# A residual kernel with conditioned weights: one in-place ring of 20 slots, additions on VectorE alone, and half of the first loads issued by ScalarE

## The chip, the cores and the metric

The kernel runs on one core of a Trainium2 chip. The metric is the device time of one execution in microseconds. A profiled execution gives the trace; its span runs from the first to the last instruction, and its own time is a little longer.

## The reference

For each of the 128 batches, a small network turns an embedding of 128 numbers into eight mixing weights; these mix eight 64x64 matrices and eight biases into the batch's own matrix and bias; that matrix is applied to the batch's x, and x is added.

```
h    = gelu(cond @ W0 + b0);  h = gelu(h @ W1 + b1)         # cond: 128 x 128, exact gelu
att  = softmax(h @ W2 + b2)                                  # 128 x 8
agg_w = einsum('bk,koi->boi', att, weight[..., 0])           # 128 x 64 x 64
agg_b = att @ bias_k                                         # 128 x 64
out  = x + einsum('boi,bih->boh', agg_w, x) + agg_b[..., None]   # x: 128 x 64 x 1024, float32
```

x and out have 33.55 MB each, all else together 0.34 MB. Every byte of x is read once and every byte of out written once.

## The kernel before

**Two stages.** The first stage makes the 128 matrices. cond, W0, b0, W1, b1, W2, b2, the eight matrices (wsets) and the biases are loaded by nine small DMAs that ScalarE issues (lines 138 to 147). TensorE, ScalarE (two Gelus, L150 and L152, and an Exp, L155) and VectorE compute att one after the other. TensorE turns att (L263), VectorE multiplies it into att_blocks (L213) and copies its turned form att_t (L218). The function mix (L269, L274), called with u = 0 and u = 1, then mixes the eight matrices into four PSUM banks each time; the identity is added there too, so that the addition of x is part of the matrix. The biases are mixed by two matmuls (L288) that stand between mix(0) and mix(1), and VectorE copies them to bias_mixed (L223). VectorE copies the low halves of the banks into blocks (L231, 16 copies) and ScalarE the high halves (L162, 16 copies).

**The main loop** runs over 32 quads of four batches. A quad is one tile of 128 partitions x 2 x 1024 numbers, 1 MB. SP loads it into a slot of ring_in (L121, 12 slots); TensorE multiplies it (L304: 8 matmuls in the program, two instructions each in the trace, 16 per quad) into two half banks of PSUM, r = 0 and r = 1; VectorE adds the bias to half 0 (L239) and ScalarE to half 1 (L170), both into a slot of ring_out (7 slots); ScalarE then issues the store of the quad (L174). PSUM holds two quads, so the matmuls of quad g wait for the additions of quad g - 2.

**Order and queues.** Every engine has its own program, in the order in which it is written; semaphores link them. SP issues only the loads of x. A load into a used slot of ring_in waits until the matmuls that read it are done (multiplied[1]). ScalarE's program is: nine small loads, Gelu, Gelu, Exp, 16 copies, then for each quad the addition and the store. A slot of ring_out is written again once its last store has landed (stored). In the trace the transfers that SP issued are queue q1, those that ScalarE issued are queue q10.

Of the kernel before, what the change touches and what calls it, by code (L numbers as in the profile page):

```python
# [5 lines left out]
def cond_resid_kernel(nc, x, cond, w0, b0, w1, b1, w2, b2, weight, bias_k, out):  # L6

    fp32 = mybir.dt.float32
    ALU = mybir.AluOpType
    ACT = mybir.ActivationFunctionType  # L10
    AX = mybir.AxisListType

    B, C, H = x.shape
    K = weight.shape[0]
    P = 2 * C
    PAIRS = B // 2
    BANK = 512
# [3 lines left out]
    T = P // Q  # L21
    QUADS = B // T
    TW = 2 * H
    IN_SLOTS = 12
    OUT_SLOTS = 7
    TR = 4
    TG = P // TR // K
    assert B == P == cond.shape[1] == w0.shape[1] == w1.shape[1]
# [4 lines left out]
    x_quads = x.rearrange("(g c s) i h -> g (s i) c h", c=2, s=2)  # L33
    out_quads = out.rearrange("(g t) (q r) h -> g (t q) (r h)", t=T, r=2)

    ctx = ExitStack()
    with ctx:
        def sb(name, shape):
            return ctx.enter_context(nc.sbuf_tensor(name, shape, fp32))

        def sem(name):
            return ctx.enter_context(nc.semaphore(name))

        ring_in = sb("ring_in", [P, IN_SLOTS, 2, H])
        ring_out = sb("ring_out", [P, OUT_SLOTS, 2, H])
        blocks = sb("blocks", [P, PAIRS, 2, P // 2])
        wsets = sb("wsets", [P, 2, P])
        att_blocks = sb("att_blocks", [P, TG, 2, PAIRS])
# [20 lines left out]
        att_t = sb("att_t", [K, B])  # L69
        bias_sets = sb("bias_sets", [K, C])  # L70
        bias_wide = sb("bias_wide", [K, 2, T, Q])
        bias_mixed = sb("bias_mixed", [P, 2, QUADS])
# [7 lines left out]
        bias_ps = bank(7, 2 * B).rearrange("p (r b) -> p r b", r=2)  # L80

        cond_in, w0_in, w1_in, w2_in = sem("cond_in"), sem("w0_in"), sem("w1_in"), sem("w2_in")
        wsets_in, bias_sets_in = sem("wsets_in"), sem("bias_sets_in")
        x_in = [sem(f"x_in{k}") for k in range(IN_SLOTS)]
        stored = [sem(f"stored{k}") for k in range(OUT_SLOTS)]
        identity_zeroed, identity_ready = sem("identity_zeroed"), sem("identity_ready")
        unfold_zeroed, unfold_ready = sem("unfold_zeroed"), sem("unfold_ready")
        ones_ready, blocks_zeroed = sem("ones_ready"), sem("blocks_zeroed")
# [6 lines left out]
        bias_widened, bias_summed, bias_ready = sem("bias_widened"), sem("bias_summed"), sem("bias_ready")  # L95
        bank_mixed = sem("bank_mixed")
        copied_low, copied_high = sem("copied_low"), sem("copied_high")
        multiplied = [sem(f"multiplied{r}") for r in range(2)]
        added = [sem(f"added{r}") for r in range(2)]

        block = ctx.enter_context(nc.Block())

# [10 lines left out]
        def out_bank(g, r):  # L113
            return psum[:, ((g % 2) * 2 + r) * H:((g % 2) * 2 + r + 1) * H]

        @block.sync
        def _(sp):
            for g in range(QUADS):
                if g >= IN_SLOTS:
                    sp.wait_ge(multiplied[1], g - IN_SLOTS + 1)  # L120
                sp.dma_start(ring_in[:, g % IN_SLOTS, :, :], x_quads[g]).then_inc(x_in[g % IN_SLOTS], 16)  # L121

        @block.gpsimd
        def _(pool):
# [11 lines left out]
        @block.scalar  # L136
        def _(act):
            act.dma_start(cond_sb[:], cond).then_inc(cond_in, 16)  # L138
            act.dma_start(w0_sb[:], w0).then_inc(w0_in, 16)  # L139
            act.dma_start(b0_sb[:], b0.rearrange("(a p) -> a p", a=1)).then_inc(w0_in, 16)  # L140
            act.dma_start(w1_sb[:], w1).then_inc(w1_in, 16)
            act.dma_start(b1_sb[:], b1.rearrange("(a p) -> a p", a=1)).then_inc(w1_in, 16)
            act.dma_start(w2_sb[:], w2).then_inc(w2_in, 16)
            act.dma_start(b2_sb[:], b2.rearrange("(a k) -> a k", a=1)).then_inc(w2_in, 16)
            act.dma_start(wsets[:].rearrange("p u m -> p (u m)"),  # L145
                          weight.rearrange("k (g o) i a -> g k (o i a)", g=TR * TG)).then_inc(wsets_in, 16)
            act.dma_start(bias_sets[:], bias_k).then_inc(bias_sets_in, 16)

            act.wait_ge(h1_summed, 1)
            nc.scalar.activation(h1_t[:], h1_ps, ACT.Gelu).then_inc(h1_ready, 1)  # L150
            act.wait_ge(h2_summed, 1)
            nc.scalar.activation(h2_t[:], h2_ps, ACT.Gelu).then_inc(h2_ready, 1)  # L152

            act.wait_ge(max_ready, 1)
            nc.scalar.activation(exps[:], logits_ps, ACT.Exp, bias=neg_max[:],  # L155
                                 accum_out=exp_sum[:]).then_inc(exps_ready, 1)

            for u in range(2):
                for t in range(TR // 2, TR):
                    act.wait_ge(bank_mixed, u * TR + t + 1)  # L160
                    for to, source in block_quarters(t, u):
                        last = nc.scalar.copy(to, source)  # L162
                    last.then_inc(copied_high, 1)

            act.wait_ge(bias_ready, 1)
            for g in range(QUADS):
                act.wait_ge(multiplied[1], g + 1)
                if g >= OUT_SLOTS:
                    act.wait_ge(stored[g % OUT_SLOTS], 16 * (g // OUT_SLOTS))
                nc.scalar.activation(ring_out[:, g % OUT_SLOTS, 1, :], out_bank(g, 1), ACT.Identity,  # L170
                                     bias=bias_mixed[:, 1, g:g + 1]).then_inc(added[1], 1)
                act.wait_ge(added[0], g + 1)
                act.wait_ge(added[1], g + 1)
                act.dma_start(out_quads[g], ring_out[:, g % OUT_SLOTS, :, :].rearrange("p r h -> p (r h)")  # L174
                              ).then_inc(stored[g % OUT_SLOTS], 16)
            for k in range(OUT_SLOTS):
                act.wait_ge(stored[k], 16 * ((QUADS - 1 - k) // OUT_SLOTS + 1))

        @block.vector
        def _(dve):  # L180
# [15 lines left out]
            for r in range(2):  # L196
# [10 lines left out]
            nc.vector.tensor_scalar(att[:], exps[:].unsqueeze(1).to_broadcast([B, TR * TG, K]), inv_sum[:], None,  # L207
                                    ALU.mult).then_inc(att_ready, 1)

            dve.wait_ge(mask_ready, 1)  # L210
            dve.wait_ge(att_turned, 1)
            for s in range(2):
                last = nc.vector.tensor_tensor(  # L213
                    out=att_blocks[:, :, s, :],
                    in0=att_ps.rearrange("p (n s) -> p s n", s=2)[:, s:s + 1, :].to_broadcast([P, TG, PAIRS]),
                    in1=group_mask[:].unsqueeze(2).to_broadcast([P, TG, PAIRS]), op=ALU.mult)
            last.then_inc(att_blocked, 1)
            nc.vector.tensor_copy(att_t[:], att_ps[0:K, :]).then_inc(att_copied, 1)  # L218

            dve.wait_ge(bias_summed, 1)  # L220
            for t in range(T):
# [11 lines left out]

            dve.wait_ge(bias_ready, 1)
            for g in range(QUADS):
                dve.wait_ge(multiplied[0], g + 1)
                if g >= OUT_SLOTS:
                    dve.wait_ge(stored[g % OUT_SLOTS], 16 * (g // OUT_SLOTS))
                nc.vector.tensor_scalar(ring_out[:, g % OUT_SLOTS, 0, :], out_bank(g, 0), bias_mixed[:, 0, g:g + 1],  # L239
                                        None, ALU.add).then_inc(added[0], 1)  # L240

        @block.tensor
        def _(pe):
# [18 lines left out]
            pe.wait_ge(att_ready, 1)  # L262
            nc.tensor.transpose(att_ps, att[:].rearrange("b g k -> b (g k)"), identity[:]).then_inc(att_turned, 1)  # L263

            def mix(u):

                for t in range(TR):
                    rows = slice(t * Q, (t + 1) * Q)
                    nc.tensor.matmul(bank(2 * t + u, BANK), wsets[rows, u, :],  # L269
                                     att_blocks[rows, :, :, :].rearrange("p g s n -> p (g s n)"),  # L270
                                     start=True, stop=False)
                for t in range(TR):
                    rows = slice(t * Q, (t + 1) * Q)
                    nc.tensor.matmul(bank(2 * t + u, BANK).rearrange("p (g b) -> p g b", g=TG),  # L274
                                     unfold[rows, :, :, :].rearrange("p r q a -> p (r q a)"),
                                     eyes[rows, t * 2 * TG:(t + 1) * 2 * TG].rearrange("p (g u) -> p u g", u=2)
                                     [:, u, :].unsqueeze(2).to_broadcast([Q, TG, B]),
                                     start=False, stop=True).then_inc(bank_mixed, 1)
# [2 lines left out]
            pe.wait_ge(unfold_ready, 1)  # L281
            pe.wait_ge(att_blocked, 1)
            mix(0)

            pe.wait_ge(att_copied, 1)
            pe.wait_ge(bias_widened, 1)
            for r in range(2):
                last = nc.tensor.matmul(bias_ps[:, r, :], bias_wide[:, r, :, :].rearrange("k t q -> k (t q)"), att_t[:],  # L288
                                        start=True, stop=True)
            last.then_inc(bias_summed, 1)  # L290
            pe.wait_ge(bias_ready, 1)
            mix(1)

# [1 line left out]
            pe.wait_ge(copied_low, TR)  # L295
            pe.wait_ge(copied_high, TR)
            for g in range(QUADS):
                pe.wait_ge(x_in[g % IN_SLOTS], 16 * (g // IN_SLOTS + 1))
                for r in range(2):
                    if g >= 2:  # L300
                        pe.wait_ge(added[r], g - 1)
                    for b in range(HB):
                        for c in range(2):
                            last = nc.tensor.matmul(out_bank(g, r)[c * C:(c + 1) * C, b * BANK:(b + 1) * BANK],  # L304
                                                    blocks[:, 2 * g + c, r, :],
                                                    ring_in[:, g % IN_SLOTS, c, b * BANK:(b + 1) * BANK],
                                                    start=True, stop=True)
                    last.then_inc(multiplied[r], 1)


# [22 lines left out]
```

## Time and profile before

| | |
|---|---|
| median of 3 runs | 173.85 us (173.72 to 174.1) |
| profiled execution: its own time | 174.84 us |
| profiled execution: span | 173.0 us |
| mean granted TensorE clock | 0.95 |
| TensorE matmul busy | 131.3 us (76%) |
| VectorE busy | 57.1 us (33%) |
| ScalarE busy | 48.4 us (28%) |
| read and written in HBM | 33.89 MB and 33.55 MB, mean 390 GB/s |
| chain that ended last | DMA 52%, TensorE 34%, VectorE 7% |

The page cuts the span into 40 slices of 4.325 us. "PEclk" and the column of that name in the windows are the TensorE clock that was granted, as a share of full speed. The busy times overlap, as the engines work side by side. A DMA has a moment of issue (the duration of the issuing instruction is the issuer's own time) and, later, one of landing, when its semaphore is full.

### The profile page before, as it was taken

The numbers are of one execution on the slowest core, as the hardware profiler recorded it, in microseconds if no ns is written. First come the engines' busy times: TensorE is split into PE (matmuls) and PEld (weight loads), VectorE is DVE, ScalarE is ACT, GpSimd is POOL, SyncE is SP. The second block draws the span as 40 slices with busy tenths as digits, with TensorE's granted clock in tenths as the row PEclk, the third lists the DMA queues.
The fourth block names the chain that finished last, engine by engine and source line by source line (L and its number), as shares of the span: only waits on it lengthen the run. The fifth ranks groups of instructions, "written<-read, shape, count | busy, mean of one in ns | idle before, by whom it ended". The sixth has DMA issues, their size and how long they took to land.

```text
span 173.0 us, 1478 instructions
## 1 busy us (share of the span) xinstructions
PE 131.3 (76%) x562; PEld 45.8 (26%) x562; DVE 57.1 (33%) x66; ACT 48.4 (28%) x54; POOL 7.9 (5%) x9
## 2 busy tenths in 40 slices
PE   0282980599999999999999997478297987269760
PEld 0151420133333333333333321112022222013210
DVE  1704099323532353244224422022022322022220
ACT  0240289122234223422332243010202231221320
POOL 8900000000000000000000000000000000000000
PEclk9999999579999999999999999879969999999995
DMA  5999999909999999999999999999999999999965
GB/s 162 408 370 409 409 409 409 401 15 351 347 423 425 425 422 429 417 427 419 428 421 424 424 423 425 425 424 429 420 423 419 424 420 422 425 425 425 397 263 242
DMA packets 14060, 67.53 MB, mean 390 GB/s; under 512 B 1252, under 2 KB 1766, under 8 KB 9958
## 3 DMA queue, kind: packets, MB, share of 16 engines
q1 hardware_dynamic: 8704, 33.56, 48.7%
q10 hardware_dynamic: 5350, 33.89, 46.8%
q8 instruction: 4, 0.07, 0.1%
q14 instruction: 2, 0.02, 0.0%
HBM read 33.89 MB, written 33.55 MB: 390 GB/s over the span
## 4 chain that ended last, share of the span: by engine, by line
DMA 52%; PE 34%; DVE 7%; ACTq 2%; ACT 1%; issue 1%; SPq 0%; DVEq 0%
DMA ring_in<-in_x_dram 47%; PE psum L304 31%; DVE blocks L231 5%; DMA bias_sets<-in_L_cond_bias_k_dram 5%; PE psum L269 1%; PE psum L274 1%; ACT ring_out L170 1%; DVE bias_mixed L223 1%; PE psum L288 0%; DVE att_blocks L213 0%; ACTq L145 0%; ACTq L140 0%; ACTq L139 0%; PE psum L263 0%; ACTq L138 0%
## 5 line engine op out<-in xcount | busy, mean ns | idle before, releaser
L304 PE MATMUL psum<-ring_in,blocks 128*64 128x512 f32 x512 | 117.8, 618 | 23.3 <-DMA ring_in<-in_x_dram 17.3
L239 DVE TENSOR_SCALAR ring_out<-psum,bias_mixed 128x1024 f32<-128x1024 f32 x32 | 41.1, 1283 | 93.9 <-PE psum L304 93.9
L304 PEld LDWEIGHTS psum<-ring_in,blocks 128*64 128x64 f32 x512 | 38.8, 142 | 103.0 <-issue 76.2
L170 ACT ACTIVATE ring_out<-psum,bias_mixed 128x1024 f32<-128x1024 f32 x32 | 35.6, 1113 | 101.8 <-PE psum L304 101.8
L162 ACT COPY blocks<-psum 64x256 f32<-64x256 f32 x16 | 9.3, 581 | 7.0 <-PE psum L274 6.8
L231 DVE COPY blocks<-psum 64x256 f32<-64x256 f32 x16 | 9.3, 583 | 0.3
L134 POOL MEMSET blocks<- 64x4096 f32 x2 | 7.0, 3506 | 0.1
L269 PE MATMUL psum<-att_blocks,wsets 32*128 32x512 f32 x16 | 4.2, 1135 | 2.0 <-DVE bias_mixed L223 1.0
L246 PE MATMUL psum<-identity,cond_sb 128*128 128x128 f32 x1 | 0.5, 474 | 5.0 <-DMA cond_sb<-in_cond_dram 5.0
L274 PE MATMUL psum<-eyes,unfold 32*128 32x512 f32 x16 | 3.9, 1056 | 0.0
L193 DVE COPY unfold<-eyes 128x32 f32<-128x32 f32 x2 | 3.1, 3054 | 0.0
L250 PE MATMUL psum<-ones,b_sb 1*128 1x128 f32 x2 | 0.8, 496 | 2.6 <-DMA b_sb<-in_L_cond_b_dram 2.6
L150 ACT ACT_TABLE_LOAD x1 | 1.3, 1283 | 5.1 <-issue 5.1
L223 DVE COPY bias_mixed<-psum 32x64 f32<-32x64 f32 x4 | 0.9, 220 | 4.6 <-PE psum L288 4.6
L263 PE MATMUL psum<-identity,att 128*128 128x128 f32 x1 | 0.5, 476 | 2.2 <-DVE att L207 2.2
L197 DVE COPY bias_wide<-bias_sets 8x128 f32<-8x128 f32 x2 | 0.3, 210 | 5.1 <-DMA bias_sets<-in_L_cond_bias_k_dram 5.1
L274 PEld LDWEIGHTS psum<-eyes,unfold 32*128 32x128 f32 x16 | 1.5, 332 | 1.9 <-issue 1.9
L269 PEld LDWEIGHTS psum<-att_blocks,wsets 32*128 32x128 f32 x16 | 1.1, 307 | 2.6 <-DVE bias_mixed L223 1.3
L246 PEld LDWEIGHTS psum<-identity,cond_sb 128*128 128x128 f32 x1 | 0.2, 180 | 5.0 <-DMA cond_sb<-in_cond_dram 5.0
L189 DVE COPY cond_t<-psum 128x128 f32<-128x128 f32 x1 | 0.3, 292 | 3.4 <-PE psum L246 3.4
L288 PEld LDWEIGHTS psum<-att_t,bias_wide 8*128 8x128 f32 x4 | 1.1, 330 | 1.0 <-issue 1.0
L155 ACT ACT_TABLE_LOAD x1 | 1.3, 1283 | 0.0
(32 smaller groups left out, 12.4 us busy)
## 6 DMA issues: line engine op xcount, KB each, us to landing
ring_in<-in_x_dram SPq DMA_DIRECT2D x32, 1024.0 KB, 22.4
out_dram<-ring_out ACTq DMA_DIRECT2D x32, 1024.0 KB, 10.6
w_sb<-in_L_cond_W_dram ACTq DMA_DIRECT2D x2, 64.0 KB
wsets<-in_L_cond_weight_dram ACTq DMA_DIRECT2D x1, 128.0 KB, 9.6
cond_sb<-in_cond_dram ACTq DMA_DIRECT2D x1, 64.0 KB, 4.2
b_sb<-in_L_cond_b_dram ACTq DMA_DIRECT2D x2, 0.5 KB
w_sb<-in_L_cond_W_dram ACTq DMA_DIRECT2D x1, 4.0 KB
b_sb<-in_L_cond_b_dram ACTq DMA_DIRECT2D x1, 0.0 KB
```

The lines of the kernel that those rows point to most:

```text
L134: nc.gpsimd.memset(blocks[s * C:(s + 1) * C, :, :, (1 - s) * Q:(2 - s) * Q], 0.0).then_inc(blocks_zeroed, 1)
L150: nc.scalar.activation(h1_t[:], h1_ps, ACT.Gelu).then_inc(h1_ready, 1)
L155: nc.scalar.activation(exps[:], logits_ps, ACT.Exp, bias=neg_max[:], accum_out=exp_sum[:]).then_inc(exps_ready, 1)
L162: last = nc.scalar.copy(to, source)
L170: nc.scalar.activation(ring_out[:, g % OUT_SLOTS, 1, :], out_bank(g, 1), ACT.Identity, bias=bias_mixed[:, 1, g:g + 1]).then_inc(added[1], 1)
L193: last = nc.vector.tensor_copy(unfold[:, r, :, r], eyes[:])
L223: last = nc.vector.tensor_copy(bias_mixed[rows, :, :], bias_ps[rows, :, :].rearrange("p r (g t) -> p t r g", t=T)[:, t, :, :])
L231: last = nc.vector.tensor_copy(to, source)
L239: nc.vector.tensor_scalar(ring_out[:, g % OUT_SLOTS, 0, :], out_bank(g, 0), bias_mixed[:, 0, g:g + 1], None, ALU.add).then_inc(added[0], 1)
L269: nc.tensor.matmul(bank(2 * t + u, BANK), wsets[rows, u, :], att_blocks[rows, :, :, :].rearrange("p g s n -> p (g s n)"), start=True, stop ...
L274: nc.tensor.matmul(bank(2 * t + u, BANK).rearrange("p (g b) -> p g b", g=TG), unfold[rows, :, :, :].rearrange("p r q a -> p (r q a)"), eye ...
L304: last = nc.tensor.matmul(out_bank(g, r)[c * C:(c + 1) * C, b * BANK:(b + 1) * BANK], blocks[:, 2 * g + c, r, :], ring_in[:, g % IN_SLOTS, ...
```

## The change

There is one ring of 20 slots in place of the two: a quad is loaded into its slot, and VectorE writes the sum of both halves back into the same slot, from which it is stored. ScalarE adds nothing any more. A load into a used slot waits for the store out of it. Of the first 20 loads, the ten even ones are issued by SP and the ten odd ones by ScalarE, behind its nine small loads and ahead of its first Gelu. The store of quad g waits, besides the additions, until quad g + 5 has been loaded. TensorE signals once for a quad (multiplied), VectorE counts its additions in one semaphore (added). VectorE copies att_t before it makes att_blocks, and the bias matmuls stand before mix(0).

```diff
@@ -21,8 +21,8 @@
     T = P // Q
     QUADS = B // T
     TW = 2 * H
-    IN_SLOTS = 12
-    OUT_SLOTS = 7
+    SLOTS = 20
+    LEAD = 5
     TR = 4
     TG = P // TR // K
     assert B == P == cond.shape[1] == w0.shape[1] == w1.shape[1]
@@ -116,9 +116,11 @@
         @block.sync
         def _(sp):
             for g in range(QUADS):
-                if g >= IN_SLOTS:
-                    sp.wait_ge(multiplied[1], g - IN_SLOTS + 1)
-                sp.dma_start(ring_in[:, g % IN_SLOTS, :, :], x_quads[g]).then_inc(x_in[g % IN_SLOTS], 16)
+                if g < SLOTS and g % 2:
+                    continue
+                if g >= SLOTS:
+                    sp.wait_ge(stored[g - SLOTS], 16)
+                sp.dma_start(ring[:, g % SLOTS, :, :], x_quads[g]).then_inc(x_in[g % SLOTS], 16)
 
         @block.gpsimd
         def _(pool):
@@ -146,6 +148,9 @@
                           weight.rearrange("k (g o) i a -> g k (o i a)", g=TR * TG)).then_inc(wsets_in, 16)
             act.dma_start(bias_sets[:], bias_k).then_inc(bias_sets_in, 16)
 
+            for g in range(1, SLOTS, 2):
+                act.dma_start(ring[:, g, :, :], x_quads[g]).then_inc(x_in[g], 16)
+
             act.wait_ge(h1_summed, 1)
             nc.scalar.activation(h1_t[:], h1_ps, ACT.Gelu).then_inc(h1_ready, 1)
             act.wait_ge(h2_summed, 1)
@@ -162,19 +167,15 @@
                         last = nc.scalar.copy(to, source)
                     last.then_inc(copied_high, 1)
 
-            act.wait_ge(bias_ready, 1)
             for g in range(QUADS):
-                act.wait_ge(multiplied[1], g + 1)
-                if g >= OUT_SLOTS:
-                    act.wait_ge(stored[g % OUT_SLOTS], 16 * (g // OUT_SLOTS))
-                nc.scalar.activation(ring_out[:, g % OUT_SLOTS, 1, :], out_bank(g, 1), ACT.Identity,
-                                     bias=bias_mixed[:, 1, g:g + 1]).then_inc(added[1], 1)
-                act.wait_ge(added[0], g + 1)
-                act.wait_ge(added[1], g + 1)
-                act.dma_start(out_quads[g], ring_out[:, g % OUT_SLOTS, :, :].rearrange("p r h -> p (r h)")
-                              ).then_inc(stored[g % OUT_SLOTS], 16)
-            for k in range(OUT_SLOTS):
-                act.wait_ge(stored[k], 16 * ((QUADS - 1 - k) // OUT_SLOTS + 1))
+
+                ahead = min(g + LEAD, QUADS - 1)
+                act.wait_ge(x_in[ahead % SLOTS], 16 * (ahead // SLOTS + 1))
+                act.wait_ge(added, 2 * g + 2)
+                act.dma_start(out_quads[g], ring[:, g % SLOTS, :, :].rearrange("p r h -> p (r h)")
+                              ).then_inc(stored[g % SLOTS], 16)
+            for k in range(SLOTS):
+                act.wait_ge(stored[k], 16 * ((QUADS - 1 - k) // SLOTS + 1))
 
         @block.vector
         def _(dve):
@@ -207,15 +208,15 @@
             nc.vector.tensor_scalar(att[:], exps[:].unsqueeze(1).to_broadcast([B, TR * TG, K]), inv_sum[:], None,
                                     ALU.mult).then_inc(att_ready, 1)
 
+            dve.wait_ge(att_turned, 1)
+            nc.vector.tensor_copy(att_t[:], att_ps[0:K, :]).then_inc(att_copied, 1)
             dve.wait_ge(mask_ready, 1)
-            dve.wait_ge(att_turned, 1)
             for s in range(2):
                 last = nc.vector.tensor_tensor(
                     out=att_blocks[:, :, s, :],
                     in0=att_ps.rearrange("p (n s) -> p s n", s=2)[:, s:s + 1, :].to_broadcast([P, TG, PAIRS]),
                     in1=group_mask[:].unsqueeze(2).to_broadcast([P, TG, PAIRS]), op=ALU.mult)
             last.then_inc(att_blocked, 1)
-            nc.vector.tensor_copy(att_t[:], att_ps[0:K, :]).then_inc(att_copied, 1)
 
             dve.wait_ge(bias_summed, 1)
             for t in range(T):
@@ -233,11 +234,10 @@
 
             dve.wait_ge(bias_ready, 1)
             for g in range(QUADS):
-                dve.wait_ge(multiplied[0], g + 1)
-                if g >= OUT_SLOTS:
-                    dve.wait_ge(stored[g % OUT_SLOTS], 16 * (g // OUT_SLOTS))
-                nc.vector.tensor_scalar(ring_out[:, g % OUT_SLOTS, 0, :], out_bank(g, 0), bias_mixed[:, 0, g:g + 1],
-                                        None, ALU.add).then_inc(added[0], 1)
+                dve.wait_ge(multiplied, g + 1)
+                for r in range(2):
+                    nc.vector.tensor_scalar(ring[:, g % SLOTS, r, :], out_bank(g, r), bias_mixed[:, r, g:g + 1],
+                                            None, ALU.add).then_inc(added, 1)
 
         @block.tensor
         def _(pe):
@@ -262,6 +262,13 @@
             pe.wait_ge(att_ready, 1)
             nc.tensor.transpose(att_ps, att[:].rearrange("b g k -> b (g k)"), identity[:]).then_inc(att_turned, 1)
 
+            pe.wait_ge(att_copied, 1)
+            pe.wait_ge(bias_widened, 1)
+            for r in range(2):
+                last = nc.tensor.matmul(bias_ps[:, r, :], bias_wide[:, r, :, :].rearrange("k t q -> k (t q)"), att_t[:],
+                                        start=True, stop=True)
+            last.then_inc(bias_summed, 1)
+
             def mix(u):
 
                 for t in range(TR):
@@ -281,13 +288,6 @@
             pe.wait_ge(unfold_ready, 1)
             pe.wait_ge(att_blocked, 1)
             mix(0)
-
-            pe.wait_ge(att_copied, 1)
-            pe.wait_ge(bias_widened, 1)
-            for r in range(2):
-                last = nc.tensor.matmul(bias_ps[:, r, :], bias_wide[:, r, :, :].rearrange("k t q -> k (t q)"), att_t[:],
-                                        start=True, stop=True)
-            last.then_inc(bias_summed, 1)
             pe.wait_ge(bias_ready, 1)
             mix(1)
 
@@ -295,17 +295,17 @@
             pe.wait_ge(copied_low, TR)
             pe.wait_ge(copied_high, TR)
             for g in range(QUADS):
-                pe.wait_ge(x_in[g % IN_SLOTS], 16 * (g // IN_SLOTS + 1))
+                pe.wait_ge(x_in[g % SLOTS], 16 * (g // SLOTS + 1))
                 for r in range(2):
                     if g >= 2:
-                        pe.wait_ge(added[r], g - 1)
+                        pe.wait_ge(added, 2 * (g - 2) + r + 1)
                     for b in range(HB):
                         for c in range(2):
                             last = nc.tensor.matmul(out_bank(g, r)[c * C:(c + 1) * C, b * BANK:(b + 1) * BANK],
                                                     blocks[:, 2 * g + c, r, :],
-                                                    ring_in[:, g % IN_SLOTS, c, b * BANK:(b + 1) * BANK],
+                                                    ring[:, g % SLOTS, c, b * BANK:(b + 1) * BANK],
                                                     start=True, stop=True)
-                    last.then_inc(multiplied[r], 1)
+                last.then_inc(multiplied, 1)
 
 
 # ---- launch: one core; inputs and outputs as the reference has them ----
```

The other parts of the diff name the semaphores anew: x_in and stored have 20 each, multiplied and added are single ones.

## Rows read from the trace of the kernel before

**Rows 1.** The page, slices of 4.325 us: GB/s that the DMA engines moved.
```profile
GB/s 162 408 370 409 409 409 409 401 15 351 347 423 425 425 422 429 417 427 419 428 421 424 424 423 425 425 424 429 420 423 419 424 420 422 425 425 425 397 263 242
```
**Rows 2.** Windows: stretch, busy of PE, PEld, DVE, ACT, POOL, PEclk, DMA share, GB/s.
```profile
28.00:32.00 4.00, 0.00 (x0) 0.00 (x0) 3.86 (x7) 2.95 (x6) 0.00 (x0) 0.70 1.03 410
32.00:36.00 4.00, 3.94 (x10) 1.38 (x12) 0.15 (x1) 0.00 (x0) 0.00 (x0) 0.50 0.67 265
36.00:40.00 4.00, 4.00 (x20) 1.42 (x18) 1.52 (x2) 1.11 (x1) 0.00 (x0) 0.95 0.15 53
...
60.00:100.00 40.00, 40.00 (x190) 14.39 (x188) 15.40 (x12) 12.55 (x12) 0.00 (x0) 1.00 1.02 424
...
172.00:173.00 1.00, 0.00 (x0) 0.00 (x0) 0.00 (x0) 0.00 (x0) 0.00 (x0) 0.50 0.00 0
```
**Rows 3.** The chain of waits in order of time: start, us, what.
```profile
32.06 45.40 PE psum L304 x201
```
**Rows 4.** Timeline of SP, several stretches: start, us of issuing, line, count.
```profile
0.75 100.54 SPq L121 DMA_DIRECT2D ring_in<-in_x_dram  x26
8.49 6.56 SPq L121 DMA_DIRECT2D ring_in<-in_x_dram  x1
17.49 2.37 SPq L121 DMA_DIRECT2D ring_in<-in_x_dram  x1
37.89 0.37 SPq L121 DMA_DIRECT2D ring_in<-in_x_dram  x1
41.32 0.37 SPq L121 DMA_DIRECT2D ring_in<-in_x_dram  x1
84.59 16.70 SPq L121 DMA_DIRECT2D ring_in<-in_x_dram  x1
```
**Rows 5.** Packets, MB per queue: whole span; to 8.45, 19.86, 101.29, 12.5 us.
```profile
q1 hardware_dynamic: 8704, 33.56, 48.7%
...
q1 hardware_dynamic: 568, 2.20, 71.1%
...
q1 hardware_dynamic: 1693, 6.55, 86.6%
...
q1 hardware_dynamic: 5747, 22.17, 55.9%
...
q10 hardware_dynamic: 735, 0.33, 9.4%
```
**Rows 6.** Packets and MB of both queues, 84.59 to 101.29 us.
```profile
q10 hardware_dynamic: 638, 4.62, 65.7%
q1 hardware_dynamic: 637, 2.42, 35.6%
```
**Rows 7.** Timeline of the first stage: start, us, engine, line, operation, idle before.
```profile
5.15 1.28 ACT L150 ACT_TABLE_LOAD   x1 [5.15 <-issue]
...
9.61 0.28 ACT L150 ACTIVATE h_t<-psum 128x128 f32<-128x128 f32 x1 [3.18 <-PE psum L252]
...
10.60 0.80 PE L256 MATMUL psum<-h_t,w_sb 128*128 128x128 f32 x2
...
14.36 0.27 ACT L155 ACTIVATE exps<-psum,neg_max 128x8 f32<-128x8 f32 x1 [1.35 <-DVE neg_max L202]
...
16.78 2.09 PE L269 MATMUL psum<-att_blocks,wsets 32*128 32x512 f32 x8 [1.01 <-DVE att_blocks L213]
...
20.65 4.75 ACT L162 COPY blocks<-psum 64x256 f32<-64x256 f32 x8 [5.93 <-PE psum L274]
...
26.29 4.73 ACT L162 COPY blocks<-psum 64x256 f32<-64x256 f32 x8 [0.89 <-PE psum L274]
```
**Rows 8.** The additions (page), the store issues (by line: min/median/max ns), the last store (timeline).
```profile
L239 DVE TENSOR_SCALAR ring_out<-psum,bias_mixed 128x1024 f32<-128x1024 f32 x32 | 41.1, 1283 | 93.9 <-PE psum L304 93.9
...
L174 ACTq DMA_DIRECT2D out_dram<-ring_out x32: 333/338/382, 39.2 to 168.5; - x32
...
168.54 0.34 ACTq L174 DMA_DIRECT2D out_dram<-ring_out  x1
```

More of the change, by code:

```diff
@@ L42, in sem @@
             return ctx.enter_context(nc.semaphore(name))
-        ring_in = sb("ring_in", [P, IN_SLOTS, 2, H])
-        ring_out = sb("ring_out", [P, OUT_SLOTS, 2, H])
+        ring = sb("ring", [P, SLOTS, 2, H])
         blocks = sb("blocks", [P, PAIRS, 2, P // 2])
@@ L83, in cond_resid_kernel @@
         wsets_in, bias_sets_in = sem("wsets_in"), sem("bias_sets_in")
-        x_in = [sem(f"x_in{k}") for k in range(IN_SLOTS)]
-        stored = [sem(f"stored{k}") for k in range(OUT_SLOTS)]
+        x_in = [sem(f"x_in{k}") for k in range(SLOTS)]
+        stored = [sem(f"stored{k}") for k in range(SLOTS)]
         identity_zeroed, identity_ready = sem("identity_zeroed"), sem("identity_ready")
@@ L97, in cond_resid_kernel @@
         copied_low, copied_high = sem("copied_low"), sem("copied_high")
-        multiplied = [sem(f"multiplied{r}") for r in range(2)]
-        added = [sem(f"added{r}") for r in range(2)]
+        multiplied = sem("multiplied")
+        added = sem("added")
         block = ctx.enter_context(nc.Block())
```

## The prediction

> **What bounds the kernel now.** I read the slices of the page first. The DMA engines move 409 to 429 GB/s from the second slice to the third from the end, except for one hole of about a slice and two weak slices behind it, and two weak ones at the end [rows 1]. The windows put the hole at 34.5 to 39 us [rows 2]: all 12 input slots are full, and no slot comes free and no store can start before the main loop of L304 has done its first quad. The chain of waits says when that loop starts: 32.06 us [rows 3], behind the weight network. Afterwards TensorE at full clock needs 3.43 us for a quad (37.89 to 41.32, the releases of two slots [rows 4]), while the load and the store of a quad, 1.049 MB each, need 2 x 1.0486 / 0.424 = 4.95 us of transfer [rows 2]. So transfers bound the steady part: 67.5 MB in 173.0 us, and only some 9 us of them are not spent at full rate. A kernel that never let the DMA engines idle would save about 8 of these, and a ring of 20 slots looks like just that.
>
> **The ring of 20 slots.** 20 loads give 20 x 2.56 = 51.2 us of loading at 410 GB/s (12 x 2.56 = 30.7 before). Loading begins at about 2.6 us (the first slice of 4.3 us moved 162 GB/s [rows 1], that is 1.7 us at 410), and the 0.34 MB of weights add 0.8, so the DMA engines have work until 54.7 us. If the first store is ready by then, nothing idles. A load into a slot now waits for the store out of it; with 20 slots this costs nothing while stores keep landing, and the extra cover is the 8 loads more.
>
> **The odd loads on ScalarE's queue.** This is the part that decides. ScalarE issues ten 1 MB loads between its nine small ones and its first Gelu, in order, and an issue is not always short. SP's trace shows it. Its ninth load is issued by 8.45 us, the tenth issue takes 6.56 us, the twelfth ends at 19.86, the 26th takes 16.70 us, 84.59 to 101.29 [rows 4]. A load is 8704/32 = 272 packets, 17 on each of the 16 DMA engines [rows 5]. What was issued and had not moved when the issue ended: (9 x 272 - 568)/16 = 118 per engine at 8.45; (12 x 272 - 1693)/16 = 98 at 19.86; (26 x 272 - 5747)/16 = 83 at 101.29 [rows 4, 5]. So a queue takes 83 to 98 packets per engine, once up to 118, and then holds its issuer. Ten loads are 170 per engine. For the last of them to be taken, 72 to 87 per engine must have moved (52 at the best).
>
> ScalarE's small loads are nearly through at 12.5 us (735 of 742 packets [rows 5]); I let the odd ones flow from 12.2. From there the two queues share packet by packet: with both backlogged, 84.59 to 101.29 us, they moved 638 and 637 packets [rows 6]. All x loads have packets of one size (SP moves them now at (1693 - 568)/(19.86 - 8.45) = 99 per us beside small ones, 106 per us when it is alone: 410 GB/s / 4096 B x 272/256 [rows 2, 5]), so ScalarE's queue gets 53 per us. I take 92 per engine as held, between the two nearest rows: (170 - 92) x 16 / 53 = 23.5 us, and the last odd issue ends at 35.7 us. The ends: 83 gives 38.4, 98 gives 33.9, 118 gives 28.1.
>
> The table load of the Gelu starts only where the last issue ended (5.15 us before [rows 7]), so it no longer hides: Gelu at 35.7 + 1.3 = 37.0 instead of 9.61 [rows 7]. Queued behind the stalled issues stand both Gelus, the Exp, the 16 copies of the high blocks; TensorE, VectorE, hence the main loop and every store wait for them.
>
> The Trainium skill, "DMA: Bandwidth & Descriptors", section "Issuing engines are not separate DMA queues", says that issuing from several engines only saves the sequencer's issue time, usually small beside the transfer. The first half speaks against a gain from a second queue, and rows 6 agree: it is the same 16 engines. The second half, taken for this kernel, would give the rival "no stall" below; the 16.70 us issue contradicts it wherever a queue is full.
>
> **From the Gelu to the main loop.** Before: 9.61 to 32.06, 22.45 us. After, at full clock: Gelu 0.28, matmuls of L256 0.80, Gelu 0.28, table load 1.28, with hops 2.75 until the Exp (4.75 before, where weights were still landing); Exp to mix(0) was 16.78 - 14.36 = 2.42, plus 0.27 as att_t is now copied first: 5.45. The third bank is ready 20.65 - 16.78 = 3.87 later, ScalarE's two batches of copies take 4.75 and 4.73: 18.8 after the Gelu [rows 7]. (The bias matmuls before mix(0) free VectorE earlier: its 9.6 us of copies end at 18.1, so ScalarE's end last. This moved part is worth 2.8 us by itself and nothing beside the stall.) But TensorE will have been without work for over 20 us; its granted clock was at half (1.2 of 2.4 GHz) at the start of the main loop, after 6 us without work, and rose some 4.3 us of matmuls later [rows 2]. 4.3 us at half do the work of 2.15, which costs mix(0) 2.1 us and the small matmuls ahead 0.3: 21.2. The ends are 18.8 and 22.5. Main loop: 37.0 + 21.2 = 58.2 us, 26 us later than before, 3.5 us after the last of the 20 loads.
>
> **Additions on VectorE.** L239 takes 1.283 us [rows 8], two per quad 2.65 with hops, under the 3.43 of TensorE: hidden. TensorE needs the half bank of quad g-2 a whole quad after its addition began. The cost is once: both halves are now added after the quad, so the first store starts 5.8 (first quad at half clock, 32.06 to 37.85 [rows 3, 4]) + 2.65 + 0.05 = 8.5 us after the loop's start. ScalarE's additions go; they waited for TensorE anyway.
>
> **Paced stores.** Store g waits for load g+5. In my timeline up to store 14 these are there long before; behind that, loads run with 4 KB packets against stores of 8 KB (637 packets carried 2.42 MB, 638 carried 4.62 [rows 6]), one third of the rate, 7.4 us each from about 74 us: the last lands near 163 us, TensorE needs it at 58.2 + 5.8 + 30 x 3.43 = 167. A held store leaves its share to loads, so the engines stay busy; I take 0, the ends 0 and 4.
>
> **The sum.** Two paths run side by side from the loop's start T0 = 58.2. TensorE: 5.8 + 31 x 3.43 + 2.7 + the last store's 4.5 (168.54 to 173.0 [rows 8]) = T0 + 119.3. Transfers: first store issued at T0 + 8.5, about 1 until bytes move, 12 loads and 32 stores, 44 x 2.473 = 108.8, a ramp of 1.4 (until the first store lands, about 4.5 us, stores alone use 2.47 of each 3.43), 1 behind the last byte (the engines are done by 172 [rows 2]) = T0 + 120.7. The later one: 178.9 us of span against 173.0. The profiled run's own time was 174.84, 1.84 over its span; the median of the runs, 173.85, is 0.85 over that span, and I add this: **179.8 us**. With the ends of the stall and of the loop's start it goes from 175.5 to 184.
>
> **Rivals.**
> *No stall.* ScalarE's queue takes all ten without holding it. Its issues for stores were never longer than 0.38 us [rows 8], but at most 7 stores of 9 packets per engine were in it, 63, so that row says nothing of 170. Then ten issues of about 0.55 end at 10.6, Gelu at 11.9, loop at about 31, and transfers are never idle: 54.7 + 108.8 + 1 = 164.5, and 165.4 in the median. Against it: SP's queue, with the same packets, held SP for 6.56 and for 16.70 us [rows 4]. The price of the stall turns to zero where T0 is below 58.2 - 14.4 = 44.
> *A short stall.* The queue takes 118 per engine, as once in SP's trace: last issue 28.1, Gelu 29.4, loop 50.6, span 171.3, median 172.2. The break-even with before is T0 = 52.3, a last issue at 29.8, 112 per engine held.
> *Later than forecast.* TensorE is the path beside the transfers, 110 us without a pause; from 60 to 100 us it held the full clock [rows 2]. A granted clock of 0.95 over the loop would add 5.5 us, and loads that land late add up to 4: 184 to 188.
> *The pacing holds stores so long that both queues idle:* 3 to 5 us; included in the last.
>
> **How the numbers follow.** Forecast 0.68, no stall 0.15, short stall 0.09, later 0.08. The range reaches from the short stall to the top of the forecast: 171.5 to 184.5, leaving out the no-stall case and most of the late one; the forecast's own range is 175.5 to 184. What counts as no change here is 0.2%. Faster: 0.15 and two thirds of 0.09, 0.21; same 0.03; slower 0.76.
>
> **What would show it.** Right: one of the issues of ScalarE's odd loads lasts several us and the last ends at 34 to 38 us; the first Gelu at 35 to 40; a hole in the slices from 55 to about 68 us; main loop from 56 to 61 at half clock first; TensorE then unbroken at 3.43 us per quad; the ending at 424 GB/s without today's weak last slices. Wrong: all odd issues done by 12 us and a Gelu at 12, or a main loop that starts at or before 45 us; then the time is near 165. If TensorE waits for loads after the loop's start, the share of the two queues is wrong.

## The result, and the profile after

The changed kernel took 181.19 us in the median of 4 runs (180.57 to 182.07), the kernel before 173.97 beside it. The ratio is 1.0413, 95% interval 1.0355 to 1.047: slower by 4%. A kernel's executions fall into a faster and a slower state; medians here count all of them and ratios only those of the faster state, so a ratio need not be the quotient of two medians. The forecast was 179.8 us, in a range of 171.5 to 184.5. The profiled execution took 180.77 us with a span of 179.0; the forecast span was 178.9.

The page of the changed kernel, its 40 slices of 4.475 us: GB/s that the DMA engines moved, to hold beside [rows 1].

```profile
GB/s 172 408 380 409 410 410 409 409 410 410 410 409 114 0 229 250 371 409 420 432 419 429 417 425 426 428 418 428 421 429 421 426 425 425 424 427 425 423 434 150
```

The hole of one slice at 36 us in [rows 1] is now wider, from about 55 to 64 us; three weak slices follow it. Of the two weak slices at the end one is gone. So one loss of the kernel before was mended and the other was made larger.

The chain of waits of the changed kernel, in order of time (start, us, what). Its largest part is the matmuls of the main loop, the second the issuing of loads on ScalarE's queue:

```profile
5.15 0.40 ACTq L152
5.56 0.03 issue
5.59 0.53 ACTq L152
...
7.28 3.84 ACTq L152
11.11 0.03 issue
11.14 4.98 ACTq L152
...
30.72 4.77 ACTq L152
35.49 0.03 issue
35.52 1.28 ACT L155
36.82 0.29 ACT h_t L155
...
55.83 111.87 PE psum L304 x512
...
167.72 1.28 DVE ring L239
```

L152 is the line of the ten odd loads. The first four issues take 0.40 to 0.56 us, the other six 3.84 to 4.98 us each: together 30.3 us in which ScalarE does nothing else. The table load and the first Gelu stand right behind, 27.2 us later than in [rows 7]; the main loop starts at 55.83 instead of 32.06 [rows 3] and then never waits again, 512 matmuls in 111.87 us.

While ScalarE was held, from 12.2 to 35.49 us, both queues moved 53 packets per us (queue, packets, MB, share):

```profile
q1 hardware_dynamic: 1231, 4.78, 51.5%
q10 hardware_dynamic: 1236, 4.76, 51.1%
```

Who waited in the changed kernel (engine, line, what for: us in total, times, longest):

```profile
ACT L155 <- issue: 35.5, 1, 35.5
DVE ring L239 <- PE psum L304: 35.4, 32, 5.8
PE psum L256 <- ACT h_t L155: 26.6, 1, 26.6
PE psum L304 <- DVE blocks L232: 8.2, 1, 8.2
```

"issue" as the releaser of a table load that no semaphore holds back is the mark to look for: the engine was kept by its own earlier instructions. TensorE's 26.6 us for the Gelu are the same delay one step on. VectorE's 35.4 us in 32 waits for the matmuls say that two additions a quad leave it time to spare.

The transfers behind the main loop's start, in windows of the changed kernel (columns as in [rows 2]):

```profile
54.00:56.00 2.00, 0.17 (x2) 0.20 (x4) 1.55 (x3) 1.55 (x3) 0.00 (x0) 0.50 0.48 190
56.00:58.00 2.00, 2.00 (x6) 0.65 (x7) 0.00 (x0) 0.00 (x0) 0.00 (x0) 0.50 0.00 0
...
64.00:76.00 12.00, 12.00 (x58) 4.35 (x56) 8.40 (x7) 0.00 (x0) 0.00 (x0) 1.00 0.87 316
...
100.00:130.00 30.00, 30.00 (x142) 10.87 (x140) 21.38 (x19) 0.00 (x0) 0.00 (x0) 1.00 1.02 424
```

### The profile page after: what moved, and what is told of

Same layout as the page of the kernel before. It is cut to its first block, busy times and chain, and to the rows that moved or that the text cites. A ratio compares the mean times of both kernels' runs of the same rounds, so it can differ in the third digit from the quotient of the medians.

```text
span 179.0 us, 1433 instructions
## 1 busy us (share of the span) xinstructions
PE 123.3 (69%) x562; PEld 46.9 (26%) x562; DVE 95.4 (53%) x98; ACT 12.8 (7%) x22; POOL 7.9 (4%) x9
## 4 chain that ended last, share of the span: by engine, by line
PE 66%; ACTq 19%; DVE 6%; ACT 2%; issue 1%; DVEq 1%
PE psum L304 63%; ACTq L152 17%; DVE blocks L232 5%; PE psum L276 1%; PE psum L281 1%; DVE ring L239 1%; ACT L160 1%; ACT L155 1%; DVEq L37 1%; PE psum L268 1%; PE psum L256 0%; ACTq L147 0%; ACTq L142 0%; ACTq L149 0%; PE psum L263 0%
## 5 line engine op out<-in xcount | busy, mean ns | idle before, releaser
L304 PE MATMUL psum<-ring,blocks 128*64 128x512 f32 x512 | 111.9, 600 | 8.2 <-DVE blocks L232 8.2
L239 DVE TENSOR_SCALAR ring<-psum,bias_mixed 128x1024 f32<-128x1024 f32 x64 | 79.2, 1280 | 35.4 <-PE psum L304 35.4
L304 PEld LDWEIGHTS psum<-ring,blocks 128*64 128x64 f32 x512 | 40.2, 139 | 79.8 <-issue 79.8
L256 PE MATMUL psum<-h_t,w_sb 128*128 128x128 f32 x2 | 0.8, 500 | 26.6 <-ACT h_t L155 26.6
L256 PEld LDWEIGHTS psum<-h_t,w_sb 128*128 128x128 f32 x2 | 0.5, 310 | 26.9 <-ACT h_t L155 26.9
L155 ACT ACT_TABLE_LOAD x1 | 1.3, 1283 | 35.5 <-issue 35.5
L276 PE MATMUL psum<-att_blocks,wsets 32*128 32x512 f32 x16 | 3.3, 862 | 0.0
L281 PE MATMUL psum<-eyes,unfold 32*128 32x512 f32 x16 | 3.0, 819 | 0.0
L268 PE MATMUL psum<-att_t,bias_wide 8*128 8x128 f32 x4 | 1.2, 456 | 0.4 <-DVE att_t L212 0.4
```

The lines of the kernel that those rows point to most:

```text
L239: nc.vector.tensor_scalar(ring[:, g % SLOTS, r, :], out_bank(g, r), bias_mixed[:, r, g:g + 1], None, ALU.add).then_inc(added, 1)
L276: nc.tensor.matmul(bank(2 * t + u, BANK), wsets[rows, u, :], att_blocks[rows, :, :, :].rearrange("p g s n -> p (g s n)"), start=True, stop ...
```

## The experiments

Two explanations stood against each other: ScalarE is held by its own full queue, and with it the weight network (the forecast's), or the in-place ring, the additions on VectorE and the pacing cost the time. The first four kernels ran on one chip, where the kernel before had 175.41 us in the median of 7 runs. The spans compared below are those of the profiled runs, one for each kernel, and not all from one chip.

**1. All first loads on SP.** In the changed kernel:

```diff
-                if g < SLOTS and g % 2:
-                    continue
...
-            for g in range(1, SLOTS, 2):
-                act.dma_start(ring[:, g, :, :], x_quads[g]).then_inc(x_in[g], 16)
```

> The changed kernel with all 20 first loads issued by SP. Theory (ScalarE is held by its own full queue): the first Gelu is back at about 9.6 us, the main loop starts at 29 to 30 us, no hole in the transfers, span 164 to 166, time 165 to 167, a ratio of about 0.955 to the kernel before. Rival (the in-place ring, the additions on VectorE or the pacing cost the time): still 178 or more, whatever issues the loads.

Measured: 168.42 us (168.29 to 168.57), ratio 0.9645, interval 0.9532 to 0.9759; span 166.5. It is faster than both kernels, with the ring, the additions on VectorE and the pacing all in it. Its slices have no hole:

```profile
GB/s 149 409 375 408 410 409 410 409 408 410 432 417 418 422 430 426 423 419 420 424 423 431 421 419 423 423 431 415 428 424 411 427 421 424 425 399 419 427 425 173
```

The rival falls, though the time is 1.4 us above the 165 to 167 expected. The odd loads on ScalarE's queue cost 12.5 us of span (179.0 against 166.5), and hid a gain of 6.5 (173.0 against 166.5). Of that gain only the pacing is measured by itself (9 and 10); the ring and the moved bias matmuls were not separated.

**2. Four odd loads on ScalarE.** In the changed kernel, SP skips only where `g < 8 and g % 2`, and ScalarE's loop is `range(1, 8, 2)`.

> The changed kernel, but ScalarE issues only quads 1, 3, 5 and 7, and SP the other 16 of the first 20. In the changed kernel the first four odd issues took 0.40 to 0.56 us each and the fifth 3.84. Theory: four fit, none is held, the last ends at 7.3 us, the Gelu waits for the matmul of L252 as before (9.5 us), main loop at 29 to 30, time 165 to 167, as with all loads on SP. Rival (any big load on ScalarE's queue delays the small ones behind or beside it, or two queues slow each other): Gelu and time lie between those of all-SP and of the changed kernel, by 4 tenths of 15 us or 6 us.

Measured: 168.64 us (168.38 to 169.63), ratio 0.9666 (0.9566 to 0.9766), span 166.9. ScalarE's timeline:

```profile
5.23 2.09 ACTq L152 DMA_DIRECT2D ring<-in_x_dram  x4
7.36 1.28 ACT L155 ACT_TABLE_LOAD   x1 [7.36 <-issue]
9.63 0.28 ACT L155 ACTIVATE h_t<-psum 128x128 f32<-128x128 f32 x1 [0.99 <-PE psum L252]
```

Four issues fit, the Gelu waits for its matmul again and runs at 9.63, as in [rows 7]. Large loads behind the small ones do no harm; being held does. A second queue gives nothing either: the time is that of all on SP, and like it above the 165 to 167 expected.

**3. The same bytes in half the packets.** ScalarE's ten odd loads read 8 KB rows. The numbers of the odd quads then lie in another order in their slots, so this kernel's output is wrong; it has the same bytes to move and the same matmuls:

```diff
+    x_wide = x.rearrange("(g t) (q r) h -> g (t q) (r h)", t=T, r=2)
...
-                act.dma_start(ring[:, g, :, :], x_quads[g]).then_inc(x_in[g], 16)
+                act.dma_start(ring[:, g, :, :].rearrange("p r h -> p (r h)"), x_wide[g]).then_inc(x_in[g], 16)
```

> The changed kernel with ScalarE's ten odd loads as 8 KB rows in place of 4 KB: the same bytes of the same quads, laid into the slot in another order, so the odd quads are multiplied with wrongly placed numbers; all else is as it was. A load is then 9 packets per DMA engine in place of 17. Theory (what a queue holds is counted in packets, about 92 per engine): ten loads are 90, none is held once the small ones are through, last odd issue by 10.6 to 12.5 us, Gelu at 12 to 14, main loop by 33, time 165 to 167. Rival (it is counted in bytes or in DMAs): with the 8 KB packets taking two thirds of the transfer, a load lands each 3.8 us, the last odd issue ends near 30 us, main loop near 49, time about 173.

Measured: 168.32 us in one run, span 166.5. ScalarE's timeline:

```profile
5.25 9.79 ACTq L153 DMA_DIRECT2D ring<-in_x_dram  x10
15.08 1.28 ACT L156 ACT_TABLE_LOAD   x1 [15.08 <-issue]
```

The ten issues end at 15.04 us and not at 35.5 or near 30. When the last ended, 9.7 MB in 9.3 loads were outstanding on the queue (issued and not yet moved), against 5.7 MB in 5.4 loads in the changed kernel, so neither bytes nor DMAs are what it counts. In packets per engine it is 84 here and 93 there; at the ends of the changed kernel's six held issues it was 89 to 93. The number is not a sharp one: at 7.25 us in the changed kernel 96 were outstanding, the small loads' packets among them, and no issue had yet been held. The expected 10.6 to 12.5 us was 2.5 us early, since 90 packets were just above what fitted and not below; the time, 165 to 167, was low as in 1 and 2.

**4. The kernel before, with six of its first twelve loads on ScalarE.**

```diff
             for g in range(QUADS):
+                if g < IN_SLOTS and g % 2:
+                    continue
...
             act.dma_start(bias_sets[:], bias_k).then_inc(bias_sets_in, 16)
+            for g in range(1, IN_SLOTS, 2):
+                act.dma_start(ring_in[:, g, :, :], x_quads[g]).then_inc(x_in[g], 16)
```

> The kernel before with one part of the change alone: of its first 12 loads, ScalarE issues the six odd ones behind its small loads. Six are 102 packets per engine. Theory: about 10 per engine must have moved, so the last odd issue ends near 15.3 us, the Gelu runs at 16.6 in place of 9.6, the main loop starts at 37 in place of 32, and as the transfers already wait for it, all of the 5 us show: 178 to 180. Rival (a second queue costs nothing): 174.

Measured: 181.32 us (180.02 to 181.61), ratio 1.0367 (1.0253 to 1.0481); span 178.2, the last issue ends at 16.14, the Gelu is at 17.46 and the loop at 37.91. The part alone, without ring, pacing or moved additions, makes the kernel slower, by 5.2 us of span between the profiled runs and by 6.4 us by the ratio; the expected 178 to 180 was 1.3 us low. The rival falls. The last issue was 0.8 us later than reckoned, the loop 0.9.

**5. Does rest slow TensorE's clock here?** The forecast added 2.4 us to the time from the Gelu to the main loop for a half clock, and the loop came 2.4 us earlier than forecast. In the changed kernel:

```diff
+            for _ in range(40):
+                nc.tensor.matmul(bank(0, P), identity[:], identity[:], start=True, stop=True)
             pe.wait_ge(h1_ready, 1)
```

> The changed kernel with 40 more matmuls (identity by identity, 128 columns, into a bank that mix overwrites) on TensorE ahead of its wait for the first Gelu; their results are not used. The forecast had taken a TensorE without work for 20 us to be at half clock when mix begins; in the changed kernel it was still granted the full clock after 26 us. Theory A (the clock falls only behind a stretch of steady matmuls): with such a stretch at 11 to 19 us the clock is at half from about 25 us, mix(0) runs at half, the main loop starts 2 us later, near 58, span near 181. Theory B (the clock stays full there for another reason): mix as in the changed kernel, loop at 55.8, span 179.

Measured: 181.52 us in one run, span 179.6, the loop at 55.97. Windows of this kernel (columns as in [rows 2]):

```profile
20.00:24.00 4.00, 2.08 (x19) 1.89 (x17) 0.00 (x0) 0.00 (x0) 0.00 (x0) 1.00 1.03 411
24.00:28.00 4.00, 0.00 (x0) 0.00 (x0) 0.00 (x0) 0.00 (x0) 0.00 (x0) 0.70 1.02 409
...
42.00:46.00 4.00, 4.00 (x24) 2.29 (x26) 0.94 (x5) 0.00 (x0) 0.00 (x0) 0.50 1.03 410
```

The same stretch of the changed kernel, and the stretch of mix(0) in the kernel before:

```profile
42.00:46.00 4.00, 4.00 (x23) 2.26 (x26) 0.90 (x5) 0.00 (x0) 0.00 (x0) 1.00 1.02 410
```

```profile
16.00:20.00 4.00, 3.22 (x16) 1.64 (x17) 0.82 (x3) 0.00 (x0) 0.00 (x0) 1.00 1.03 410
```

Neither theory holds as written. The granted clock did fall to half behind the added matmuls (A) and stood there through mix(0), and yet mix(0) took no longer (B): 24 matmuls in 4 us at 0.50, 23 at 1.00. The timelines say why. First the second call of mix in the kernel before; then, in the changed kernel, the end of its first call and the whole of the second:

```profile
22.39 2.09 PE L269 MATMUL psum<-att_blocks,wsets 32*128 32x512 f32 x8 [1.01 <-DVE bias_mixed L223]
24.26 1.93 PE L274 MATMUL psum<-eyes,unfold 32*128 32x512 f32 x8
```

```profile
43.97 1.97 PE L281 MATMUL psum<-eyes,unfold 32*128 32x512 f32 x8
45.68 1.12 PE L276 MATMUL psum<-att_blocks,wsets 32*128 32x512 f32 x8
46.59 1.07 PE L281 MATMUL psum<-eyes,unfold 32*128 32x512 f32 x8
```

Mix(1) of the changed kernel, right behind mix(0), needs about half the time of any mix before it. So both mixes of the kernel before ran at the slow rate already, though its rows carry a granted clock of 1.00, and the 3.87 us that the forecast read off them were the slow figure. The half clock was counted twice. That the slow rate is the half clock is inferred from the factor of two and from the equal time at 0.50; no row shows it directly.

**6. Unpaced stores.** All first loads on SP, and without the two lines `ahead = ...` and `act.wait_ge(x_in[ahead % SLOTS], ...)`.

> The kernel of the first experiment (all loads on SP) without the wait of a store for the load five quads on. Theory (the pacing moves loads ahead of stores at the end, so that the last loads don't leave a tail): without it the last load lands later than 145 us, by 8 to 12, TensorE and VectorE then add 6.3 us with only one or two stores left, the last slices fall below 300 GB/s, span 168 to 170 in place of 166.5. Rival (20 slots are cover enough): no difference, 166.5.

Measured: 170.12 us (168.88 to 171.19), ratio 0.9716 (0.963 to 0.9803), span 167.1 in the profiled run. That run lost only 0.6 us of span to experiment 1, and its last load landed at 145.5 and not 8 to 12 us later. 9 and 10 settle the question.

**7 and 8. Seven and nine odd loads on ScalarE.** As in 2, with 14 and 18 in place of 8.

> The changed kernel with ScalarE issuing quads 1 to 13 (seven odd loads), SP the rest. Theory: 119 packets per engine against 92 that fit, the last issue ends at 20.3 us, Gelu at 21.6, loop at 40.6; this is below the 43.3 at which the span reaches 166.5 (123.2 behind the loop's start in the changed kernel), so a stall of 12 us costs nothing: time as with all loads on SP, 168.4. Rival (each us of stall costs a share of a us): 168.4 plus 12/27 of 12.8, about 174.

> The changed kernel with ScalarE issuing quads 1 to 17 (nine odd loads), SP the rest. Theory: 153 packets against 92, last issue at 30.6, Gelu at 31.9, loop at 50.9, span 50.9 + 123.2 = 174.1, 5 us below the changed kernel and 7.6 above all-on-SP: time about 176, a ratio of 1.01 to before. Rival (only the tenth load meets a limit): time as with all on SP.

Measured on one chip, where the kernel before had 175.66: seven, 168.97 us (168.48 to 169.16), ratio 0.9657 (0.9581 to 0.9733), span 166.7; nine, 177.09 us (175.79 to 177.7), ratio 1.0107 (1.0024 to 1.019), span 174.0. ScalarE's timeline with seven, then with nine:

```profile
5.15 15.96 ACTq L152 DMA_DIRECT2D ring<-in_x_dram  x7
21.14 1.28 ACT L155 ACT_TABLE_LOAD   x1 [21.14 <-issue]
```

```profile
5.11 25.76 ACTq L152 DMA_DIRECT2D ring<-in_x_dram  x9
30.90 1.28 ACT L155 ACT_TABLE_LOAD   x1 [30.90 <-issue]
```

Both rivals fall. Held together, the runs give the price of the stall by where the loop starts:

| odd loads on ScalarE | last issue ends | held per engine then | loop starts | span |
|---|---|---|---|---|
| 4 | 7.3 | 97, none held back | 30.7 | 166.9 |
| 10, wide | 15.0 | 84 | 35.4 | 166.5 |
| 7 | 21.1 | 90 | 41.5 | 166.7 |
| 9 | 30.9 | 92 | 50.9 | 174.0 |
| 10 | 35.5 | 93 | 55.8 | 179.0 |

(Held: packets issued less packets moved, by 16; for ten loads (10 x 272 + 742 - 1976)/16. A wide load is 144 packets.) A loop start 11 us later costs nothing. In the last two rows each us costs one: span less start is 123.1 and 123.2. If that holds down to the span of 166.5, the knee is at 166.5 - 123.2 = 43.3; no run has its loop start between 41.5 and 50.9.

**9 and 10. Paced and unpaced again, five rounds each.** The kernels of 1 and 6.

> All first loads on SP, paced: the kernel of the first experiment again, beside its unpaced form on the same chip. Expected: 168.4 again, span 166.5.

> All first loads on SP, unpaced, again. In the profiled runs of the first pair the last load landed at the same moment (145.0 and 145.5 us), and four quads in place of two were left to multiply behind it; the last slices were at 280 and 251 GB/s. Theory (pacing is worth the transfers left idle there, 3 slices short by 40 to 170 GB/s, near 1 us, more where the runs of it spread): 0.5 to 2 us slower than the paced one. Rival: the same within 0.3 us, and the first difference was scatter.

Measured: paced 168.53 us (167.84 to 168.89), ratio 0.9645 (0.9601 to 0.969); unpaced 171.14 us (169.69 to 171.41), ratio 0.9781 (0.9731 to 0.9831). Pacing is worth 2.6 us, more than the 0.5 to 2 expected. The chain of the paced kernel, then of the unpaced one, where the last load landed 13.8 us later and left too few stores to cover what follows it:

```profile
109.84 34.71 DMA ring<-in_x_dram
144.55 0.04 issue
144.60 7.11 PE psum L299 x32
```

```profile
118.18 40.17 DMA ring<-in_x_dram
158.35 0.04 issue
158.40 3.68 PE psum L297 x16
```

The slices of the unpaced one end at 246, 176 and 247 GB/s, the loss of [rows 1]. Its first profiled run (6) happened to get its last load early; what decides that stays open.

**11. Additions shared again.** All first loads on SP, paced; ScalarE adds half 1 ahead of each store, VectorE half 0. The waits of TensorE and of the store are changed to match.

```diff
+                act.wait_ge(multiplied, g + 1)
+                nc.scalar.activation(ring[:, g % SLOTS, 1, :], out_bank(g, 1), ACT.Identity,
+                                     bias=bias_mixed[:, 1, g:g + 1]).then_inc(added_act, 1)
                 ahead = min(g + LEAD, QUADS - 1)
...
-                for r in range(2):
+                for r in range(1):
```

> All first loads on SP, paced, but ScalarE adds half 1 again (in place in the ring) ahead of each store, VectorE half 0. Theory (the additions lie under TensorE's 3.43 us in either form): 168.4. Rival (a store that waits for its load holds the next addition on ScalarE, TensorE stalls two quads on, and the end comes later): 170 or more.

Measured: 168.65 us (168.26 to 169.01), ratio 0.965 (0.9587 to 0.9713), span 167.2; the paced kernel of 9 had 168.53 on the same chip. Who waited:

```profile
PE psum L305 <- ACT ring L170: 14.1, 7, 3.0
```

The stall that the rival describes is there, TensorE waits seven times for ScalarE's additions, but it lies beside the transfers and the time does not grow: 170 or more was the rival's figure. So the additions cost nothing in either form, and only VectorE's form leaves TensorE without such waits.

## Why the prediction was right or wrong, point by point

- **What bounds:** right. The best kernel has no hole and no tail, and its span of 166.5 us is nearly all transfers at the full rate; the no-stall rival, which the odd loads' issues ruled out for the changed kernel, gave 164.5 for that case, 2 us low.
- **The stall:** right, and well sized. Forecast: last odd issue at 35.7, Gelu at 37.0; measured 35.49 and 36.82. The rate of the queue was 53 packets per us as taken. The queue held 93 packets per engine, of 92 taken; experiments 3, 7 and 8 found 84 to 92. That 92 came so close is partly luck, as the rows it was taken from reached from 83 to 118. The Trainium skill, "DMA: Bandwidth & Descriptors", section "Issuing engines are not separate DMA queues", has two halves here. That all queues share the same DMA engines, experiments 1 and 2 bear out (168.42 and 168.64 us: no gain from the second queue). That issue time is usually small beside the transfer failed where the queue was full: 30.3 us of issuing for ten loads.
- **From the Gelu to the main loop:** this step failed. 21.2 us were taken, 19.0 measured. The 2.4 us added for a half clock were already in the rows at the slow rate (experiment 5). The value without that term, 18.8, was the one to take, though the forecast meant it for a full clock. The bias matmuls moved ahead of mix(0) were put at 2.8 us; in experiment 1 the loop starts 21.0 us behind its Gelu instead of 22.45, so they and the earlier copy of att_t give about 1.4.
- **Additions on VectorE:** right: first store at 63.93, 8.1 us behind the loop's start (8.5 forecast), and TensorE never waited.
- **Paced stores:** taken as 0, and nothing in the changed kernel speaks against it: TensorE's loop took 111.87 us without a wait and the transfers ran at 424 GB/s. No run left the pacing out of the changed kernel itself. The queue of the loads had moved its last packet by 157 us, where 163 was forecast.
- **The transfers behind the loop's start:** mis-sized. T0 + 120.7 was the sum, T0 + 123.2 came out. The largest part is the end, for which 1 us was taken: the last slice of 4.475 us moved 150 GB/s, which is 2.9 us lost. The start was taken as 1 us until bytes move and 1.4 of ramp, until the first store lands. It lasted 12 us at 316 GB/s, 12 x (1 - 316/424) = 3.1 us in place of 2.4. SP issued loads only at 68.01, 72.33 and 80.39 us while stores went out every 3.4 us; since a load waits for a store to land, that is the likely reason, but it was not tested. The first store came 0.4 us early. Together with small losses between, this is +2.5, and the doubled clock term is -2.4 (58.2 against 55.83). The two cancel in the span: that 178.9 met 179.0 so closely is luck, though the path and the stall behind it were right.
- **From the span to the median:** 0.85 us were added; the median lies 2.2 above the profiled span, as the four runs' spans went from 178.8 to 180.3.

## What to carry to other kernels

A DMA issue is an instruction of the engine that gives it, and once the queue is full it lasts until there is room, 3.8 to 5.0 us for a 1 MB load here; loads that can wait belong on an engine with nothing behind them, or only as many of them ahead of computation as the queue takes. Count packets, not bytes, issued less moved; then ask whether the delay reaches the first store before the other loads run out, since up to that point it was free here. Two parts of one change can hide each other: here a ring, pacing and an earlier start worth 6.5 us of span stood behind a stall worth 12.5.

## What was not expected of the hardware

- The limit of a queue is one of packets: 84 to 93 per DMA engine were outstanding at the end of a held issue, whether a packet had 4 or 8 KB (9.7 MB of wide packets, 5.7 of the others). What sets the exact number stays open: SP's queue once had 118 [rows 4, 5].
- The column of the granted clock read 1.00 for matmuls that ran at the slow rate (2.09 us for eight, against 1.12 later in the changed kernel). In the first stage of these kernels the durations told the speed and the column did not. The column first fell, to 0.70, in 28 to 32 us in the kernel before [rows 2], in the rest behind the mixes; in experiment 5 it fell to 0.70 in 24 to 28 us, in the rest behind the added matmuls.
